# Count matrix of a graph layer from two small one-hots a tile, summed per three tiles in PSUM and added in SBUF

**Profile.** The page is one execution under the profiler, slowest core; times in us unless marked ns, Lnnn a source line. Parts: engine busy times, 40 slices in busy tenths (PEclk is TensorE's granted clock), DMA queues, the critical chain, the costliest instruction groups (busy, mean ns, idle before and its releaser), DMA issues.

```text
span 868.5 us, 14934 instructions
## 1 busy us (share of the span) xinstructions
PE 821.8 (95%) x5345; PEld 683.0 (79%) x5345; DVE 568.4 (65%) x983; ACT 328.1 (38%) x636; POOL 235.4 (27%) x237
## 2 busy tenths in 40 slices
PE   2999999999999999989699999999999899999994
PEld 1989999888888888868577777777768788788883
DVE  4899999445223244465699999999985421233577
ACT  2612212221112100042488888888873221111110
POOL 2000000000000000034577767777710000244454
PEclk9999999999999999999799999999999899999998
DMA  5201001001000112048788888888830110110143
GB/s 204 57 0 49 1 0 49 1 1 49 1 2 21 64 38 85 22 126 323 218 254 262 260 244 245 250 244 248 249 120 25 49 49 0 49 49 23 63 151 125
DMA packets 56579, 92.68 MB, mean 107 GB/s; under 512 B 6132, under 2 KB 27880, under 8 KB 56526
## 3 DMA queue, kind: packets, MB, share of 16 engines
q0 software_dynamic: 13360, 43.79, 16.5%
q1 hardware_dynamic: 37598, 37.82, 14.0%
q10 hardware_dynamic: 5568, 10.36, 3.4%
HBM read 81.53 MB, written 10.42 MB: 106 GB/s over the span
## 4 chain that ended last, share of the span: by engine, by line
PE 82%; issue 9%; DVE 6%; DMA 2%; POOL 1%; ACT 0%; DVEq 0%; SPq 0%; ACTq 0%; POOLq 0%
PE ps L1176 30%; PE ps L1209 13%; PE ps L1304 5%; PE ps L1306 4%; PE ps L1305 4%; PE ps L1317 4%; PE ps L1318 4%; PE ps L1169 3%; PE ps L1250 3%; PE ps L1249 3%; PE ps L1390 3%; PE ps L1293 2%; DMA p_table<-va 1%; PE ps L1326 1%; PE ps L1214 1%
## 5 line engine op out<-in xcount | busy, mean ns | idle before, releaser
L453 POOL DMA_INDIRECT gathered<-p_table,srcI x167 | 158.0, 946 | 69.1 <-issue 49.2
L1209 PE MATMUL ps<-hot_dst,hot_src 128*128 128x128 f16 x1830 | 116.5, 223 | 4.5 <-DVE hot_src L849 4.4
L440 POOL TENSOR_TENSOR xt<-x,h 128x512 f32<-128x512 f32 x10 | 13.1, 1320 | 384.9 <-ACT h L598 384.9
L1209 PEld LDWEIGHTS ps<-hot_dst,hot_src 128*128 128x128 f16 x1830 | 105.5, 99 | 10.1 <-DVE hot_src L849 8.2
L958 DVE TENSOR_TENSOR ps<-ps,gathered 128x1024 f32<-128x1024 f32 x84 | 101.9, 1213 | 2.4 <-PE ps L1306 2.4
L966 DVE SCALAR_TENSOR_TENSOR m_lo<-ps,m_hi 128x1024 fp32r<-128x1024 f32 x84 | 100.5, 1198 | 0.0
L849 DVE TENSOR_SCALAR hot_src<-iota,srcF 128x1280 f16<-128x1280 f16 x183 | 100.1, 547 | 0.0
L618 ACT ACTIVATE m_hi<-ps 128x1024 fp32r<-128x1024 f32 x84 | 85.4, 1017 | 7.5 <-DVE ps L958 6.8
L1176 PE MATMUL ps<-slotA_hi,hT_hi 128*128 128x512 f32 x192 | 76.9, 401 | 1.0 <-DVE hT_lo L833 1.0
L1250 PE MATMUL ps<-u_lo,AT_r 128*128 128x512 f32 x200 | 77.9, 389 | 0.0
L1249 PE MATMUL ps<-u_hi,AT_r 128*128 128x512 f32 x200 | 77.9, 389 | 0.0
(11 more groups left out here) (224 smaller groups left out, 1622.0 us busy)
## 6 DMA issues: line engine op xcount, KB each, us to landing
ea<-in_edge_attr SPq DMA_DIRECT2D x83, 128.0 KB, 4.0
stage<-in_L_gnn_W_hh SPq DMA_DIRECT2D x3, 1024.0 KB, 5.5
stage<-in_L_gnn_W_ih SPq DMA_DIRECT2D x3, 1024.0 KB, 5.3
gathered<-p_table,srcI POOLq DMA_INDIRECT x167, 4.1
h_stash<-h ACTq DMA_DIRECT2D x10, 256.0 KB, 4.2
p_table<-va ACTq DMA_DIRECT2D x10, 256.0 KB, 4.0
xh_stash<-xt SPq DMA_DIRECT2D x10, 256.0 KB, 8.8
te<-h_stash SPq DMA_DIRECT2D x10, 256.0 KB, 2.9
```

The lines of the kernel that those rows point to most:

```text
L453: pool.indirect_dma_start(out=gathered[b][:, j * D:(j + 1) * D], out_offset=None, in_=p_table[:, :], in_offset=bass.IndirectOffsetOnAxis(a ...
L1209: pe.matmul(A[:, s * P:(s + 1) * P], hot_src[j][:, s * P:(s + 1) * P], hot_dst[j][:, :], start=False, stop=False)
```

**Starting point.**

- median of 3 executions: 868.63 us (867.64 to 868.76)
- the profiled execution, its own time: 870.33 us
- its span: 868.5 us, 14934 instructions
- granted clock of TensorE, mean: 0.986
- PE busy: 821.8 us (95%)
- DVE busy: 568.4 us (65%)
- ACT busy: 328.1 us (38%)
- POOL busy: 235.4 us (27%)
- from 20 to 158.5 us: PE 134.78, DVE 126.41, ACT 38.54 us busy
- from 158.5 to 190 us: PE 31.50, DVE 10.17, ACT 9.44 us busy

**Task.**

```python
def sage_conv(x, src, dst, Wl, bl, Wr):
    msg = x[src]
    summed = jax.ops.segment_sum(msg, dst, num_segments=N_NODES)
    cnt = jax.ops.segment_sum(jnp.ones((src.shape[0],), x.dtype), dst, num_segments=N_NODES)
    mean = summed / jnp.maximum(cnt, 1.0)[:, None]
    return mean @ Wl.T + bl + x @ Wr.T
...
h = jnp.maximum(_layernorm(x, axis=-1), 0.0)
# first network: two sage_conv layers, relu after each
h = jax.nn.relu(sage_conv(h, src, dst, Wl0, bl0, Wr0))
h = jax.nn.relu(sage_conv(h, src, dst, Wl1, bl1, Wr1))
...
# second network: an edge network over all edges, a segment sum, a GRU cell, batch norm
```

**Modification.** All tiles but the last (a short one, whose counts go through the general loop below) are taken once, in order, 166 in all, in groups of three. A source node is split into its block (node / 128) and its place in the block. VectorE makes a one-hot of the places (128x128) and one of a key, 32 x block + (destination - base of the group) (128x320); one matmul with 320 columns adds their product to a PSUM bank. After three tiles VectorE adds the 128x320 sum to 32 columns of each block of AT in SBUF, at a base that it loads into a register. AT is zeroed first, on GpSimd. A loop (`general_way`) takes tile 166, or everything where a group of three spans over 32 destinations. The jobs and the twelve matmuls of each first source product (three per `step_u`) stand between the tiles. The counts per destination come from a reduction over AT on VectorE and a matmul against ones, in `product_sv` of layer 0. The batch norm constants are made later, in the GRU's first stage.

```diff
+GA = 3
+MA = FULL // GA
+NA = MA + 1
+AW = 32
+NWA = NP // AW
+A_MAX = NP - AW
+TRIPLE_OF = [range(GA * g, min(GA * (g + 1), FULL)) for g in range(NA)]
+RB = 4
+GENERAL_AT = 20
+U_AT = 64
...
-JOBS = []
-for _c in range(NT):
-    if _c < 2 * KC:
-        JOBS.append((("Wl0", "Wr0")[_c // KC], _c % KC))
-    if _c >= 2:
-        JOBS.append(("h", _c - 2))
-JOBS += [("h", NT - 2), ("h", NT - 1)]
+JOBS = [("Wl0", k) for k in range(KC)]
+for _n in range(NT):
+    JOBS.append(("h", _n))
+    if 2 <= _n < 2 + KC:
+        JOBS.append(("Wr0", _n - 2))
+FIRST_H = KC
+PHASE_A = len(JOBS)
...
+        ring = Part(w1b_at, 4 * KB)
+        hot_b = [ring(f"hot_b{j}", [P, P], f16) for j in range(RB)]
+        hot_k = [ring(f"hot_k{j}", [P, NT * AW], f16) for j in range(RB)]
...
+        asum = [stage[:, j, D:D + ED] for j in range(2)]
...
-        psA = [ps[:, 0:3 * D], ps[:, 3 * D:6 * D]]
         psT = [bank[6], bank[7]]
+        psO = bank[4][:, 0:NT * AW]
+        psG = [bank[2][:, 0:NT * AW], bank[3][:, 0:NT * AW]]
...
+            pool.memset(ones1[:, :], 1.0).then_inc(S["const"], 1)
+            pool.memset(AT[:, :, :], 0.0).then_inc(S["at_zero"], 1)
...
-            act.wait_ge(S["tab_ready"], 1)
-            exact = act.value_load(tab[0:1, 27:28], min_val=0, max_val=1)
-            visits = Visits(act)
-            for c in range(NT):
-                visits.load(c)
-
-                act.wait_ge(S["counts_done"], c + 1)
-                counts = psA[c % 2][:, 0:NP].rearrange("p (s d) -> p s d", s=NT)
-                with act.If(exact > 0):
-                    act.activation(AT[:, :, c * P:(c + 1) * P], counts, ACT.Copy)
-                with act.Else():
-                    act.activation(AT_r[:, :, c * P:(c + 1) * P], counts, ACT.Copy)
-                act.activation(cnt[:, c:c + 1], psA[c % 2][:, NP:NP + 1], ACT.Copy).then_inc(S["counts_out"], 1)
-                if c < 2 * KC:
-                    hi_part(("Wl0", "Wr0")[c // KC], c % KC)
-                if c == 0:
-                    ln_root(0)
-                elif c == 1:
-                    make_h(0)
-                    make_h(1)
-                else:
-                    hi_part("h", c - 2)
-                    make_h(c)
+            hi_part("Wl0", 0)
+            hi_part("Wl0", 1)
+            ln_root(0)
+            hi_part("Wl0", 2)
+            hi_part("Wl0", 3)
+            make_h(0)
+            make_h(1)
+            for name, k in JOBS[FIRST_H:PHASE_A]:
+                hi_part(name, k)
+                if name == "h" and k + 2 < NT:
+                    make_h(k + 2)
...
+            link(dve.tensor_scalar(reach[:, 2, :], reach[:, 0, :], float(A_MAX), None, ALU.min))
+            link(dve.tensor_tensor(reach[:, 3, :], reach[:, 1, :], reach[:, 2, :], ALU.subtract))
+            link(dve.tensor_reduce(narrow[:, 0:1], reach[:, 3, :], AX.X, ALU.max))
+            link(dve.tensor_scalar(narrow[:, 1:2], narrow[:, 0:1], float(AW - 1), None, ALU.is_le))
+            dve.tensor_scalar(narrow[:, 2:3], narrow[:, 1:2], -8192.0, 8191.0, ALU.mult, ALU.add)
+            link(dve.tensor_scalar(narrow[:, 3:4], reach[:, 2, NA:NA + 1], narrow[:, 1:2], None, ALU.mult))
+            link(dve.tensor_scalar(reach[:, 4, :], reach[:, 2, :], narrow[:, 2:3], None, ALU.add))
...
+            dve.tensor_scalar(placeF[:, :], bank[5][:, 256:256 + TC], 1.0, None, ALU.add)
+            dve.tensor_scalar(keyF[:, :], bank[5][:, 0:TC], 1.0, None, ALU.add)
+            dve.tensor_scalar(from_w[:, :], from_w[:, :], narrow[:, 3:4], None, ALU.add)
+            dve.tensor_tensor(keyA[:, :].rearrange("p (g t) -> p g t", t=GA),
+                              bank[5][:, 0:NA * GA].rearrange("p (g t) -> p g t", t=GA),
+                              reach[:, 4, 0:NA].unsqueeze(2).to_broadcast([P, NA, GA]), ALU.subtract)
+            dve.tensor_copy(tab[0:1, 0:NA], reach[0:1, 2, 0:NA])
+            dve.tensor_scalar(tab[0:1, 64:65], narrow[0:1, 1:2], float(1 - NWA), float(NWA), ALU.mult, ALU.add)
+            dve.tensor_scalar(tab[0:1, 65:66], narrow[0:1, 1:2], float(1 - ET), float(ET), ALU.mult, ALU.add)
+            dve.tensor_scalar(tab[0:1, 66:67], narrow[0:1, 1:2], float(ET - 1), None, ALU.mult)
+            dve.tensor_copy(tab[0:1, 67:68], narrow[0:1, 3:4]).then_inc(S["tab_ready"], 1)
...
+            def tile_hots(t):
+                if t >= RB:
+                    dve.wait_ge(S["hot_used"], t - RB + 1)
+                dve.tensor_scalar(hot_b[t % RB][:, :], iota16[:, 0:P], placeF[:, t:t + 1], None, ALU.is_equal)
+                dve.tensor_scalar(hot_k[t % RB][:, :], iota16[:, :], keyA[:, t:t + 1], None, ALU.is_equal)\
+                   .then_inc(S["hot_ready"], 1)
+
+            def add_counts(g):
+                base = dve.value_load(tab[0:1, g:g + 1], min_val=0, max_val=A_MAX)
+                dve.wait_ge(S["hot_used"], TRIPLE_OF[g][-1] + 1)
+                if g:
+                    dve.wait_ge(S["a_added"], g)
+                else:
+                    dve.wait_ge(S["at_zero"], 1)
+                if GA * g + GA + 1 > GENERAL_AT:
+                    dve.wait_ge(S["one_all"], 1)
+                o = AT[:, :, bass.ds(base, AW)]
+                dve.tensor_tensor(o, psG[g % 2].rearrange("p (s d) -> p s d", s=NT), o, ALU.add)\
+                   .then_inc(S["a_added"], 1)
+
+            def column_sums(n):
+                dve.tensor_reduce(asum[n % 2], AT[:, :, n * P:(n + 1) * P].rearrange("p s d -> p d s"), AX.X, ALU.add)\
+                   .then_inc(S["asum_made"], 1)
+
+            def counts_of(n):
+                dve.wait_ge(S["cnt_done"], n + 1)
+                dve.tensor_copy(cnt[:, n:n + 1], bank[n % 2][:, 0:1])
+                link(dve.tensor_scalar(rcnt[:, n:n + 1], bank[n % 2][:, 0:1], 1.0, None, ALU.max))
+                dve.reciprocal(rcnt[:, n:n + 1], rcnt[:, n:n + 1]).then_inc(S["cnt_out"], 1)
+                dve.wait_ge(S["cnt_out"], n + 1)
+
+            def general_way():
+
+                dve.wait_ge(S["a_added"], (GENERAL_AT - 1) // GA)
+                windows_a, tiles_a = general_rounds(dve)
+                off = dve.value_load(tab[0:1, 66:67], min_val=0, max_val=ET - 1)
+                base_a = dve.value_load(tab[0:1, 67:68], min_val=0, max_val=A_MAX)
+                with dve.Fori(0, windows_a) as w:
...
+                    with dve.Fori(0, tiles_a) as t:
...
+                        dve.tensor_scalar(one_b[:, :], iota16[:, 0:P], placeF[:, bass.ds(tile, 1)], None, ALU.is_equal)
+                        dve.wait_ge(S["one_step"], w * 4 + 4)
+                        dve.tensor_scalar(one_k[:, :], iota16[:, :], keyW[:, bass.ds(tile, 1)], None, ALU.is_equal)\
+                           .then_inc(S["one_ready"], 1)
+                        dve.wait_ge(S["one_used"], w * ET + t + 1)
+                        dve.wait_ge(S["one_added"], w * ET + t + 1)
+                        o = AT[:, :, bass.ds(at, AW)]
+                        dve.tensor_tensor(o, psO.rearrange("p (s d) -> p s d", s=NT), o, ALU.add)\
+                           .then_inc(S["one_added"], 1)
+                dve.drain().then_inc(S["one_all"], 1)
+
             dve.wait_ge(S["tab_ready"], 1)
-            visits = Visits(dve)
-            dve.wait_ge(S["tile_tables"], 1)
-            for c in range(NT):
-                base, v0, v1 = visits.of(c)
-                with dve.Fori(v0, v1) as v:
-                    t = first_tile(dve, v, base)
-                    for j in range(U):
-
-                        dve.wait_ge(S["hot_used"], v * U + (j + 1))
-                        dve.tensor_scalar(hot_dst[j][:, :], iota16[:, c * P:(c + 1) * P],
-                                          dstF[:, bass.ds(t + j, 1)], None, ALU.is_equal)
-                        dve.tensor_scalar(hot_src[j][:, :], iota16[:, :], srcF[:, bass.ds(t + j, 1)], None,
-                                          ALU.is_equal).then_inc(S["hot_ready"], 1)
-
-                if 0 < c <= 2 * KC:
-                    lo_part(("Wl0", "Wr0")[(c - 1) // KC], (c - 1) % KC)
-                if c == 0:
+            for t in range(FULL):
+                tile_hots(t)
+                if t >= GA + 1 and t % GA == 1:
+                    add_counts((t - GA - 1) // GA)
+                if t == 10:
+                    edge_tables()
+                if t == GENERAL_AT:
+                    general_way()
+                if t == 27:
                     dve.wait_ge(S["sums_made"], 2 * NT + 1)
                     dve.tensor_scalar(mv[:, :, 0], sums[:, 1, :], -1.0, None, ALU.mult)
                     link(dve.tensor_scalar(mv[:, :, 1], sums[:, 2, :], 1.0 / D, None, ALU.mult))
                     ln_begin(0)
-                if c == 1:
+                if t in (28, 29):
+                    lo_part("Wl0", t - 28)
+                if t == 31:
                     ln_finish(0)
-                if c >= 3:
-                    lo_part("h", c - 3)
-            lo_part("h", NT - 3)
-            dve.wait_ge(S["counts_out"], NT)
```

(254 more changed lines are left out.)

97 lines of the change are left out of this document (16 added, 81 removed).

**Predicted.** VectorE was taken to bound the counting; its steps and two column sums put the aggregation 20 to 58 us earlier, likeliest 43, with everything behind moving along and later stages losing perhaps 1 us: 826 us, range 805 to 848.

**Outcome.** Change in run time: +6.1%.

The changed kernel takes 922.71 us (median of 5 executions, 917.12 to 923.14) against 868.63 us (5 executions, 866.52 to 871.51): a ratio of 1.061, with a 95% interval of 1.058 to 1.064. It is slower by 54 us. The profiled execution took 917.12 us, with a span of 915.2 us; it is the shortest of the five, 5.6 us under their median, and what the other four spend more stands in no trace.

A forecast was written before the change was run, and what follows sets the result against it.

The forecast's parts named there:

- sum for the counting: Building the count matrix before the aggregation: VectorE steps added up to end at 129 to 167 us, plus 3 us.
- everything behind moves with it: Stages from the aggregation on: they would shift earlier with its start, 20 to 58 us, likeliest 43 us.
- The two bounds: Start of the aggregation: at least 20 us and at most 58 us earlier than 190.58 us.
- later stages: Stages behind the start of the aggregation: they would lose perhaps 1 us to the extra VectorE work.
- The tiles were to begin at 15 us: Start of the kernel: the VectorE work on the tiles was counted from 15 us on.
- The tiles and what stands between them: VectorE from 15 us: 55 groups 83 to 121 us, low parts 17 us, tables, general loop and layer norm 14 us.
- A group of three tiles: VectorE's one-hots, add and register load for three tiles: 1.5 to 2.2 us, 55 groups 83 to 121 us.
- the slope between 128 and 1280 columns: VectorE's one-hots: 0.30 us over 1152 columns, giving some 0.21 us for the key and 0.37 us for the pair.
- The register load: Loading each group's base on VectorE: between nothing (hidden) and 0.7 us a load.
- Two column sums: Between the end of the tile work and the aggregation: 3 us.
- TensorE has only about 60 us of work here: TensorE before the aggregation, source products included: about 60 us of work, so VectorE sets the end.

**Why the prediction was wrong, though its sum for the counting was right.**

The prediction gave 826 us (805 to 848) and the kernel took 922.71 us, slower than the 868.63 us before.

**The step that failed was "everything behind moves with it".** It took the aggregation behind the counts, the product of the count matrix AT with u, as unchanged. The change replaced the test behind the switch `exact` that picks its arithmetic: what had asked for the tiles in a chunk now asks whether the tiles are in order, and the row from which the last tile's lowest and highest destination come covers the last 128 edges, 126 of them tile 165's. That pair gives 1249 - 1242 = 7 > 0 on this data. **The main cause of the slowdown is that both layers' aggregations ran as fp32 products instead of pairs of fp32r products.** With this pair left out of the test (and AT written under its fp32r name) the changed kernel took 824.84 us, 98 us less. (Below this is the kernel with the test mended.) The kernel before, sent the fp32 way, took 963.35 us, 96 us more than 867.27 us. The cost shows twice, with and without the new counting.

**Where the 98 us are.** The two profiled executions, of the changed kernel and of the one with the test mended, are 92.9 us apart (915.2 and 822.3 us of span). Of these 5.4 us lie before the aggregation of layer 0, 42.0 us in it, 4.8 us between the layers and 42.4 us in the aggregation of layer 1; the stages behind give 1.7 us back. The other 5 us come with the medians: that of the changed kernel lies 5.6 us above its profiled execution, and no trace shows where. Ten products of a block take 8.69 us in the changed kernel, 0.87 us each; two fp32r matmuls of that size start 0.23 us apart, so 0.45 us. A block takes 12.00 us against 7.96 us with the test mended, so 4.0 us in each of 20 blocks, 81 us. The Trainium skill, FP8 and Floating Point Precision, section "TensorE Precision Notes", has true FP32 as four passes through the array; by that rule the trace agrees, 0.87 us against 4 x 0.23 = 0.91 us. The rest is the sum of the high and low parts, 6.1 us of VectorE before each layer's aggregation, for which TensorE waited (layer 0 starts at 148.6 us instead of 143.2 us; in layer 1 the wait shows as a bracket of 4.6 us), and the first block behind each of these waits, 10.5 instead of 8.7 us. The granted clock reads 0.50 from 148 to 152 us and 0.59 from 306 to 310 us, the starts of these two blocks, and 1.00 from 156 and from 310 us on.

**The sum for the counting came out, in part by terms that offset each other.** It said that VectorE would set the pace and the aggregation start 20 to 58 us earlier, likeliest 43 us, so at 148 us. With the test mended it started at 143.2 us, 47 us earlier than the 190.2 us before. The kernel took 42.4 us less than the one before; of the 4.6 us between, 3 us are that the profiled execution of the kernel before ran 3 us above the 867.27 us of this comparison. The two bounds, with the 1 us for later stages, give 812 to 850 us; the lower end of the range, 805 us, rests on no term of the sum. The terms:

- The tiles were to begin at 15 us. They began at 21.7 us, because the zeroing of AT on GpSimd held VectorE's first casts for 8 us. With the zeroing split between GpSimd and ScalarE they began at 14.2 us and the kernel (test mended) took 817.34 us, 7.5 us less. This price was not in the sum at all; the diff showed the memset, 12800 elements in each partition.
- The tiles and what stands between them were put at 114 to 152 us, some 130 us by the likeliest start. They took 116.5 us, from 21.7 to 138.2 us, the low end. This made good for the late beginning.
- A group of three tiles was put at 1.5 to 2.2 us. In an undisturbed stretch of the changed kernel it is 1.52 us, from one add to the next (timeline of VectorE: start, duration):

```profile
108.59 0.48 DVE L845 TENSOR_TENSOR AT<-ps,AT 128x320 f32 x1
108.99 0.24 DVE L831 TENSOR_SCALAR hot_b<-iota,placeF 128x128 f16<-128x128 f16 x1
109.15 0.29 DVE L832 TENSOR_SCALAR hot_k<-iota,keyA 128x320 f16<-128x320 f16 x1
109.36 0.24 DVE L831 TENSOR_SCALAR hot_b<-iota,placeF 128x128 f16<-128x128 f16 x1
...
110.11 0.48 DVE L845 TENSOR_TENSOR AT<-ps,AT 128x320 f32 x1
```

  The small one-hot steps by 0.16 us, the 320 wide one by 0.21 us, as the slope between 128 and 1280 columns had said, and the add by 0.40 us. The register load leaves no gap here: it is hidden.
- Two column sums were put at 3 us. They take 4.64 us, 2.3 us for 1280 elements each, read at a stride of a row of AT.
- The later stages were to lose perhaps 1 us to the extra VectorE work. With the test mended the aggregation of layer 0 took 76.9 us from its first to its last start, against 74.7 us before; the rest of the kernel behind it took no longer than before.
- "TensorE has only about 60 us of work here" was too low: from 20 to 140 us it was busy for 85 us. The conclusion held, VectorE sets the end. With the ten source products behind the tiles the kernel (test mended) took 847.93 us, 23.1 us more than with them between the tiles. So of the 42.4 us that the counting and its order gain, 23 come from the products between the tiles.

**A slower TensorE was not what cost time.** In the run with the products behind the tiles the granted clock was 0.50 from 100 to 130 us (the 1.2 GHz level), and VectorE was busy for all 30.00 us of them, with an add every 1.52 us: the clock of an engine off the path cost nothing there. The changed kernel itself was granted 1.00 from 80 to 140 us. The time ended on the slower side by a branch that no term of the sum had looked at.

**What to carry to other kernels.**

When a diff touches a value that a branch reads, work out the branch on the real data before any duration is summed: list the rewritten conditions, and test them at the tail (short tiles, rows loaded with an overlap), where a test for order or range breaks first. A fallback that computes the same thing hides itself; it shows as a line of another name in the groups and as a step in the table of stage starts, so compare the lines of the stages that the change was not meant to touch. Look also at the large clears at the start: here the path waited for VectorE, whose casts a clear on GpSimd held up, and ScalarE could take seven tenths of it.

**What the runs showed of the hardware that was not expected.**

- A GpSimd memset held VectorE's casts until its end: casts of 128 and 256 elements, 0.22 and 0.28 us in the kernel before, were 8.04 us long and the second ended 0.2 us after a 10.75 us memset, and they were 0.67 us long beside a 3.29 us one. The Trainium skill, SBUF — State Buffer, section "Who interferes with whom", says that GpSimd and VectorE's two-port modes take a shared pair of ports as an exclusive lock, and the later one blocks fully; these traces agree for the casts.
- A reduction on VectorE over 1280 fp32 elements at a stride of 5120 bytes took 2.29 to 2.46 us, 1.8 to 1.9 ns an element; an add of 512 in the kernel before took 0.69 us, 1.3 ns an element. How much of that is the stride and how much the operation no run here separates.
- With the source products taken out of the tiles TensorE was granted half its clock (0.50 from 100 to 130 us), and three tiles still took 1.52 us, since VectorE sets their pace.
- After the 8.47 us in which TensorE stood idle its granted clock read 0.50 (from 148 to 152 us), and the first block of ten fp32 products took 1.8 us longer than a later one. In the kernel before, sent the fp32 way, the first block took 11.66 us against 8.58 us, with a granted clock of 0.53 from 194 to 200 us.
